# 2,048-byte rows at one offset modulo 2048 for the tiles that TensorE streams in the mixture

### What is the reference?

```python
h = tok(x, W, b)                                   # signature scan over 63 steps, then a projection
h = h + attn(layernorm(h), Wq, Wk, Wv)
# ffn(xf), xf = layernorm(h):
x1 = silu(einsum('td,eid->tei', xf, w1))           # 64 experts, 64 wide
x3 = einsum('td,eid->tei', xf, w3)
y = einsum('tei,eid->ted', x1 * x3, w2)
routed = einsum('ted,te->td', y, comb)             # comb: softmax of the top 6 gate scores, else 0
shared = silu(xf @ w_sg.T) * (xf @ w_su.T) @ w_sd.T
out = h + routed + shared
```

### What was edited?

The four tiles that TensorE streams in the mixture get rows of 512 float32 (2,048 bytes) of which the first 504 are used. A tile of 200 float32 (800 bytes) that nothing uses is declared ahead of the hidden tiles. The tiles declared behind `x_hi` move by 32 or more bytes. No instruction is added or left out, and each has the same shape.

```diff
+LINE = 512
...
-        x_hi = sb("x_hi", [P, GT], F32R)
-        x_lo = sb("x_lo", [P, GT], F32R)
+        x_hi = sb("x_hi", [P, LINE], F32R)[:, 0:GT]
+        x_lo = sb("x_lo", [P, LINE], F32R)[:, 0:GT]
...
-        hid_hi = sb("hid_hi", [P, HID_SLOTS, GT], F32R)
-        hid_lo = sb("hid_lo", [P, HID_SLOTS, GT], F32R)
+        align = sb("align", [P, 200])
+        hid_hi = sb("hid_hi", [P, HID_SLOTS, LINE], F32R)[:, :, 0:GT]
+        hid_lo = sb("hid_lo", [P, HID_SLOTS, LINE], F32R)[:, :, 0:GT]
```

### Where does the old version spend its time?

How to read it: one execution, slowest core, us unless ns; L and a number is a source line. 1 busy time by engine, 2 the same in 40 slices (tenths; PEclk the granted TensorE clock), 3 DMA queues, 4 the chain that set the end, 5 groups by cost and what they waited for, 6 DMA issues and landing times.

```text
span 1714.6 us, 30700 instructions
## 1 busy us (share of the span) xinstructions
PE 1688.9 (99%) x8021; PEld 1383.5 (81%) x8021; DVE 1296.4 (76%) x2997; ACT 841.3 (49%) x1478; POOL 981.5 (57%) x1110
## 2 busy tenths in 40 slices
PE   6999999999999999999999999999999999999998
PEld 4888888888878888888888888888888888888887
DVE  8888888888767777777777777777767777777765
ACT  2111111111046666666666566666666666665654
POOL 5666666655425555565555555565555556555555
PEclk9999999999999999999999999999999999999999
DMA  3101011100024545544545454555454554455453
GB/s 97 29 29 29 29 29 29 29 19 10 16 59 104 130 105 126 126 106 113 125 114 117 118 117 106 126 123 115 107 125 113 119 129 108 114 118 122 106 129 79
DMA packets 103703, 156.10 MB, mean 91 GB/s; under 512 B 11044, under 2 KB 100892, under 8 KB 103680
## 3 DMA queue, kind: packets, MB, share of 16 engines
q1 hardware_dynamic: 103680, 155.83, 38.8%
HBM read 145.45 MB, written 10.32 MB: 91 GB/s over the span
## 4 chain that ended last, share of the span: by engine, by line
PE 96%; DVE 2%; issue 1%; ACT 0%; DMA 0%; POOL 0%; POOLq 0%; SPq 0%; DVEq 0%; ACTq 0%
PE x_ps L1125 8%; PE x_ps L1135 7%; PE x_ps L1126 7%; PE x_ps L1131 7%; PE x_ps L1139 7%; PE y_ps L1165 7%; PE y_ps L1164 7%; PE x_ps L1132 7%; PE y_ps L1167 7%; PE u_ps L977 7%; PE u_ps L979 7%; PE u_ps L978 7%; PE u_ps L999 3%; PE ta_ps L986 2%; PE pa L1063 2%
## 5 line engine op out<-in xcount | busy, mean ns | idle before, releaser
L493 POOL TENSOR_TENSOR scaled<-sig,cbb 128x504 f32<-128x504 f32 x512 | 659.1, 1292 | 518.8 <-ACT sig L616 458.5
L916 DVE TENSOR_TENSOR x_ps<-x_ps,scaled 128x504 f32<-128x504 f32 x512 | 351.2, 689 | 264.2 <-POOL scaled L493 261.6
L622 ACT ACTIVATE hid_hi<-x_ps 128x504 fp32r<-128x504 f32 x544 | 322.1, 592 | 218.1 <-DVE x_ps L916 200.2
L616 ACT ACTIVATE sig<-x_ps 128x504 f32<-128x504 f32 x544 | 322.6, 593 | 216.6 <-PE x_ps L1135 183.9
L921 DVE TENSOR_TENSOR hid_lo<-x_ps,hid_hi 128x504 fp32r<-128x504 f32 x544 | 365.9, 673 | 26.7 <-ACT hid_hi L622 25.1
L1125 PE MATMUL x_ps<-x_hi,w_hi 128*128 128x504 f32 x544 | 230.3, 423 | 2.0 <-DVE cbb L951 0.3
L526 ACT ACTIVATE at_hi<-ta_ps 128x512 fp32r<-128x512 f32 x63 | 37.8, 599 | 374.1 <-PE t_ps L988 374.1
L1135 PE MATMUL x_ps<-x_lo,w_hi 128*128 128x504 f32 x544 | 212.9, 391 | 0.0
L1131 PE MATMUL x_ps<-x_hi,w_hi 128*128 128x504 f32 x544 | 212.9, 391 | 0.0
L1165 PE MATMUL y_ps<-hid_hi,w_lo 128*128 128x504 f32 x544 | 212.7, 391 | 0.0
L1164 PE MATMUL y_ps<-hid_hi,w_hi 128*128 128x504 f32 x544 | 212.6, 391 | 0.0
(11 more groups left out here) (147 smaller groups left out, 2423.7 us busy)
## 6 DMA issues: line engine op xcount, KB each, us to landing
cbb<-routing_weights SPq DMA_DIRECT2D x254, 504.0 KB, 5.9
chunk<-ffw SPq DMA_DIRECT2D x16, 408.0 KB, 3.2
h_tokens<-h_sb SPq DMA_DIRECT2D x63, 64.0 KB, 1.5
out<-y_sb SPq DMA_DIRECT2D x32, 126.0 KB
h_tok<-h_tokens SPq DMA_DIRECT2D x30, 126.0 KB
routing_weights<-combT SPq DMA_DIRECT2D x32, 63.0 KB, 2.1
ws_raw<-wt SPq DMA_DIRECT2D x2, 512.0 KB, 6.1
ws_more<-wt SPq DMA_DIRECT2D x2, 512.0 KB, 7.7
```

The lines of the kernel that those rows point to most:

```text
L493: nc.gpsimd.tensor_tensor(scaled[:, q % 2, :], sig[:, q % 2, :], cbb[:, k % 2, (q - 2) % BATCH, :], ALU.mult).then_inc(s_sc, 1)
L916: nc.vector.tensor_tensor(hid, hid, factor, ALU.mult).then_inc(s_h, 1)
```

### How long did it take before?

| what | value |
|---|---|
| time, median of 3 (lowest to highest) | 1717.48 us (1716.15 to 1718.26) |
| the profiled execution: its time, its span | 1716.49 us, 1714.6 us |
| TensorE matmul busy | 1688.9 us, 99% of the span |
| VectorE, ScalarE, GpSimd busy | 1296.4, 841.3, 981.5 us |
| granted TensorE clock | 1.00 |
| share of the DMA engines, 100 to 300 us (stage one) | 0.10 |
| share of the DMA engines, 900 to 1100 us (mixture) | 0.50 |

### Faster or slower?

Run time stayed within half a per cent, down by 0.25%.

| | before | after |
|---|---|---|
| median of 15 runs | 1718.06 us | 1713.48 us |
| lowest to highest | 1716.15 to 1719.17 us | 1711.59 to 1715.09 us |
| span of the profiled execution | 1714.6 us | 1711.4 us |
| mixture, one group, typical | 76.04 us | 75.76 us |
| mean distance from one 504-column matmul's start to the next | 228.2 ns | 227.0 ns |

The ratio is 0.9975, with a 95% interval of 0.9967 to 0.9983: the kernel is faster by a quarter of a per cent. The last line of the table is worked out from the exact starts of the trace, over the 4,586 places where two matmuls of 504 columns follow each other in less than 300 ns.

The account below looks back on a forecast made before the run. The prediction took TensorE to bound the kernel, with 96% of the chain of waits. It summed 544 pairs x 0.00 us and a fraction of a microsecond for changed collisions to 1717.0 us, range 1709 to 1721 us.

Parts of the forecast that it names:

- likeliest case: Whole kernel: the time stays within 0.2% of the time before, chance 0.64.
- way to a gain: Mixture: the aligned layout brings each of 544 pairs from 2.06 to 2.04 us, 11 us back, 1707 us; held less likely.
- the case that it gave 0.22: Whole kernel: faster by over 0.2%, chance 0.22.
- TensorE bounds the kernel: Whole kernel: TensorE holds 96% of the chain of waits; mixture matmuls follow without gap, so only start-to-start distance counts.
- the offset carries no price: Mixture: pairs with hidden tiles at different offsets modulo 2048 both take 2.06 us, so 544 pairs change by 0.00 us each.
- Stage one: Stage one already has 2,048-byte-multiple rows; its nine 512-column matmuls take 2.07 or 2.04 us, a spread not due to layout.
- The way to a loss: Mixture: reads and other engines' and transfers' writes meet more often, each pair takes 2.08 us, 11 us more, 1728 us.

### Why the prediction held its range and missed its likeliest case

The main cause: the tiles that TensorE streams in the mixture began at offsets that differed modulo 128 bytes, and the change made them agree. That took the mean distance from one 504-column matmul to the next from 228.2 to 227.0 ns, a typical group from 76.04 to 75.76 us, and the kernel from 1718.06 to 1713.48 us. The range of 1709 to 1721 us held in part by luck, because the effect was small: the prediction's own way to a gain, 1707 us, lay outside it. The prediction gave the offset no price at all and put 0.64 on a change within 0.2%, and the measured 0.25% lies in the case that it gave 0.22. All variants side by side, where rows of 2,016 bytes are those without unused columns:

| layout of the streamed tiles | mean distance | group | median |
|---|---|---|---|
| before: rows of 2,016 bytes, offsets differ by 32, 64 and 96 bytes modulo 128 | 228.2 ns | 76.04 us | 1718.06 us |
| x_hi and x_lo at one offset, hidden tiles as before | 228.2 ns | 76.03 us | 1717.58 us |
| streamed rows as before, hidden tiles 64 bytes on, other engines' tiles moved | 228.0 ns | 75.99 us | 1717.52 us |
| rows of 2,112 bytes: multiples of 64 bytes | 227.8 ns | 75.94 us | 1716.51 us |
| one offset modulo 512, four modulo 2048 | 227.0 ns | 75.75 us | 1713.16 us |
| after: one offset modulo 2048 | 227.0 ns | 75.76 us | 1713.48 us |
| one offset, 32 bytes past a multiple of 64 | 226.8 ns | 75.69 us | 1710.79 us |
| rows of 2,176 bytes: multiples of 128, all different modulo 2048 | 226.6 ns | 75.63 us | 1711.05 us |

The four layouts whose offsets agree modulo 128 are the four with the shortest distances, 226.6 to 227.0 ns. They have something else in common, and no run separates the two: in all four every streamed row begins 0 or 32 bytes past a multiple of 128, so that its 2,016 bytes touch 16 blocks of 128 bytes, while in the other four layouts some rows begin 64 or 96 bytes past it and touch 17. A price paid by each row of 17 blocks doesn't fit, though: on average 3.2 of nine matmuls streamed such a row before, and 1.2 of nine with x_hi and x_lo put at one offset, and the mean distance was 228.2 ns both times. The run that would decide, all streams 64 bytes past a multiple of 128, was not made.

Point by point:

- That TensorE bounds the kernel, and that only the distance from start to start can move the end, was right: the 0.28 us by which each of 16 groups became shorter make 4.5 of the 4.6 us.
- That the offset carries no price was wrong, and this is the step that failed. It was drawn from two neighbouring pairs of the kernel before, whose hidden tiles lie in different slots and which both took 2.06 us. Other pairs of the same trace did not agree: the three that begin at 993.99, 996.06 and 998.10 us took 2.07, 2.04 and 2.05 us by the lines below. Over the 238 pairs of the middle groups that have no attention between them, nine matmuls took 2.042 to 2.070 us before the change, with a mean of 2.054 us, and 2.039 to 2.045 us after it, with a mean of 2.040 us.

```profile
993.99 0.39 PE L1125 MATMUL x_ps<-x_hi,w_hi 128*128 128x504 f32 x1
...
996.06 0.40 PE L1125 MATMUL x_ps<-x_hi,w_hi 128*128 128x504 f32 x1
...
998.10 0.39 PE L1125 MATMUL x_ps<-x_hi,w_hi 128*128 128x504 f32 x1
...
1000.15 0.39 PE L1125 MATMUL x_ps<-x_hi,w_hi 128*128 128x504 f32 x1
```

- Even so, comparing slots within one mixed layout can't give the price of the mixture, since every pair has mixed offsets: with the two x tiles alone put at one offset the group stayed at 76.03 us, and the matmuls that stream them were as slow as before. And the timeline's rows are given to 0.01 us, while the price averaged over all distances is 9 x (228.2 - 227.0) = 11 ns for nine matmuls, one unit of the last digit.
- The way to a gain that the prediction named, each pair down from 2.06 to 2.04 us, 11 us in all, was the right mechanism with the wrong size, and it was held less likely than no change. Pairs did go to 2.04 us. But 2.06 us was the cost of the pairs looked at, not of the average pair: at 228.2 ns nine matmuls average 2.054 us, and after the change 2.043 us. The term measured 0.28 us for a group of 34 pairs, 0.008 us a pair, in place of 0.02; longer distances behind attention matmuls took back a part of the 11 ns.
- Stage one, which streams rows that are multiples of 2,048 bytes, was read rightly as a stage that has the layout already. Its 2.04 us per nine matmuls was the floor that the mixture then reached, though its matmuls have 512 columns and the mixture's 504: both mostly take 226 to 227 ns. What was missed is that before the change the mixture's shorter matmuls cost more than stage one's longer ones, a sign of something being lost, and that stage one's slower stretch of 2.07 us came just behind transposes.
- The way to a loss, more collisions with the accesses of transfers and other engines, did not appear. With the other engines' tiles moved as the change moves them and the streamed rows kept short, the kernel took 1717.52 us (ratio 0.9997, interval 0.9988 to 1.0007). With all streamed tiles 32 bytes further on, the mean distance was 226.8 ns where ScalarE or VectorE was busy, against 226.7 and 226.6 ns where it was not; for GpSimd it was 226.7 against 226.9 ns, and with packets of transfers under way 226.8 against 226.7 ns. The Trainium skill, SBUF — State Buffer, section "Who interferes with whom", states that TensorE and ScalarE never wait on anyone; for TensorE these numbers agree.

What stays open is the mechanism. The granted clock was 1.00 over the mixture, the upper of the two levels, 2.4 GHz, at which 504 columns are 210 ns and 512 are 213.3 ns if one column takes one cycle, and the steady distance of both is 226.7 ns. The Trainium skill, TensorE: Matmul & The Clock Gate, section "Wait — 56ns, not 53.3ns?", gives columns / 2.4 GHz + about 2.5 ns between starts. By that a 504-column matmul would cost an estimated 212.5 ns; the traces show 14 to 16 ns more, depending on the layout, so the measurement decides here. Nor is it known why the layout with different multiples of 128 bytes (75.63 us) and the one 32 bytes on (75.69 us) are a little faster than the change itself (75.76 us); the profiles show the latter two differing in the pairs behind attention matmuls. Nor do the runs show what a common offset of 64 or 96 bytes past a multiple of 128 would cost, or the hidden tiles put right without the x tiles.

### What carries over to other kernels?

Where TensorE runs without gaps, let all rows that it streams in turn begin at multiples of 128 bytes. That takes rows that are a multiple of 128 bytes and also tiles that begin at one: here the row was padded from 2,016 to 2,048 bytes, and without the unused tile of 800 bytes the hidden tiles would have begun 96 bytes past a multiple. Putting right only x_hi and x_lo brought nothing. Judge such an effect over a whole period of the schedule (a group of 76 us), since single distances scatter by 13 ns without telling the mean, and a timeline in hundredths of a microsecond hides a nanosecond that is paid 4,900 times. If matmuls with fewer columns cost more than longer ones elsewhere in the kernel, something is being lost that a layout may give back.

### What did the runs show of the hardware?

- Matmuls of 504 and of 512 columns had the same steady distance, 226.7 ns, when the streams agreed modulo 128 bytes.
- Starting 32 bytes off a multiple of 64 bytes cost nothing (1710.79 us with all streams there). Layouts whose streams disagreed modulo 128 cost 227.8 to 228.2 ns per matmul, those that agreed 226.6 to 227.0 ns.
- The start distances of a mixed layout, 222 to 235 ns, are fixed by the place in the schedule: 263 of 286 places vary by no more than a nanosecond over 14 groups.
- Other engines and transfers at work beside a matmul changed its mean distance by at most 0.5 ns in the kernel before, and with packets under way the distance was the shorter one (228.0 against 228.5 ns).
- The same scatter came with a mean of 228.2 ns in the kernel before and of 226.6 ns with multiples of 128 bytes.
